# Layer-2 self-attention: both score products for four heads at once, in a ring of bank pairs

## The edit

The second score product is issued for four heads, and both products share a ring of three pairs of banks (0 to 5): an operation takes two pairs, and each pair is released as soon as its half of the maxima or exponentials is done. Other units alternate between banks 7 and 6, before or behind the second product of a slot; only one key and one query projection stand ahead of the slots. The attention products of a group run in one slot. The softmax sums are picked into 16 columns, inverted there, widened by ScalarE, turned by TensorE and multiplied in on VectorE. Loads are signalled in two parts, the reciprocal deviations of batch 0 stand ahead of the clears of two buffers, and semaphores are cleared by ranges at the end of each stage, in the whole kernel.

```diff
-        for s in sems:
-            nc.gpsimd.sem_clear(s)
+        nums = sorted(s.num for s in sems)
+        for n in nums:
+            if n - 1 not in nums:
+                last = n
+                while last + 1 in nums:
+                    last += 1
+                nc.gpsimd.sem_clear(range(n, last + 1))
...
-    SLOTS = ITEMS + 11
+    AHEAD = 7
+    SLOTS = ITEMS + 15
+    TILE = (0, 3, 2, 1)
+    CHUNK = (1, 0, 3, 2)
...
-        pT = k.sb("probs_T", [P, 4, 2, T], st)
+        pT = k.sb("probs_T", [P, 8, 2, T], st)
...
-        inv = k.sb("inv_sum", [P, 2, T], st)
-        oT = k.sb("attended_T", [P, GR, T], st)
+        inv = k.sb("inv_sum", [P, 2, HG * TT], st)
+        wide = k.sb("inv_sum_wide", [P, T], st)
+        sum_rows = spread[:, :].rearrange("p (h d) -> p h d", d=32)[:, :, 0]
+        oT = k.sb("attended_T", [P, 2, GR, T], st)
...
+            if b < B and s in (0, 4, 8):
+                return [("key", b, s // 4 + 1, 7)]
+            if b + 1 < B and s == 12:
+                return [("key", b + 1, 0, 7)]
+            if b < B and s in (2, 6):
+                return [("value", b, s // 4, 7)]
+            if s in (10, 14):
+                turn = [("turn", b + 1, 0, 6)] if s == 10 and b + 1 < B else []
+                last = 6 if b == B and s == 14 else 7
+                return turn + ([("out", b - 1, s // 4 - 2, last)] if 1 <= b <= B else [])
+            if b + 1 < B and s == 11:
+                return [("turn", b + 1, 1, 7)]
+            return []
+
+        def behind(n):
+            b, s = n // PER, n % PER
+            if b < B and s in (1, 5, 9):
+                return [("query", b, s // 4 + 1, 6)]
+            if b + 1 < B and s == 13:
+                return [("query", b + 1, 0, 6)]
+            if s % 4 == 2 and 0 <= n - 6 < ITEMS:
+                return [("max", b, (n - 6) // 4, 6)]
+            if attend_at(n) is not None:
+                return [("pick", b, attend_at(n), 7)]
+            if attend_at(n - 1) is not None:
+                return [("spread", b, attend_at(n - 1), 6)]
+            return []
...
+        def pair_banks(o, j):
+            first = 2 * ((2 * o + j) % 3)
+            return slice(first, first + 2)
...
-                for w in (wq, wk, wv, wo, block_mask, spread, *k.stage_rows):
+                for w in (wk, wq):
+                    sp.dma_start(w.dst[:, :, :], w.src[:, :, :]).then_inc(keys_loaded, 16)
+                for w in (block_mask, wv, *k.stage_rows, spread, wo):
...
                         pe.wait_ge(sums_copied, i + 1)
-                        pe.matmul(ps[:, bank, :], spread[:, :], ou[:, i % 2, :], start=True,
-                                  stop=True).then_inc(sums_spread, 1)
+                        for t in range(TT):
+                            last = pe.matmul(ps[:, bank, HG * t:HG * t + HG], ou[:, i % 2, t * P:(t + 1) * P], sum_rows,
+                                             start=True, stop=True)
+                        last.then_inc(sums_picked, 1)
+                    elif kind == "spread":
+                        pe.wait_ge(inverse_copied, i + 1)
+                        for t in range(TT):
+                            last = pe.transpose(ps[:, bank, t * P:(t + 1) * P], wide[:, t * P:(t + 1) * P],
+                                                k.ident[:, :])
+                        last.then_inc(sums_spread, 1)
...
+                def pair_emptied(o, j):
+                    before = 2 * o + j - 3
+                    if before < 0:
+                        return
+                    kind, i = op_at(before // 2)
+                    pe.wait_ge(maxed if kind == "score" else exped, 2 * i + before % 2 + 1)
...
-                    if n:
-                        pe.wait_ge(maxed, n)
+                    for j in range(2):
+                        pair_emptied(o, j)
                     for h in range(HG):
...
                     pe.wait_ge(max_added, q + 1)
-                    if n:
-                        pe.wait_ge(exped, n)
-                    for i in range(2):
...
-                def attend(q, c):
-                    b, g, a = q // GR, q % GR, 4 * q + 3 - c
-                    pe.wait_ge(cut, 2 * a + 2)
...
+                    for j in range(2):
+                        pair_emptied(o, j)
                     for h in range(HG):
...
+                def attend(q):
+                    b, g = q // GR, q % GR
+                    if g == 0:
+                        pe.wait_ge(v_made, 2 * (b + 1))
+                    for i, c in ((2, 3), (0, 1), (1, 0), (3, 2)):
+                        if i >= 2:
+                            pe.wait_ge(cut, 2 * (4 * q + i) + 2)
+                        for h in range(HG):
...
-                pe.wait_ge(loaded, LOADS)
+                before = {7: ("turn", 0, 0), 6: ("turn", 0, 1)}
                 unit("turn", 0, 0, 7)
                 unit("turn", 0, 1, 6)
...
+                pe.wait_ge(keys_loaded, 32)
+                unit("key", 0, 0, 5)
+                unit("query", 0, 0, 4)
                 for n in range(SLOTS):
-                    first, second = units_at(n)
                     if n < ITEMS:
                         score(n)
-                    for u in first:
-                        emptied(*before)
-                        unit(*u, 7)
-                        before = u
-                    if n == 5:
-                        pe.wait_ge(v_made, 2)
-                    if score_T_at(n):
-                        score_T(*score_T_at(n), 0)
-                    if attend_at(n):
-                        attend(*attend_at(n))
-                    if score_T_at(n):
-                        score_T(*score_T_at(n), 1)
-                    for u in second:
-                        emptied(*before)
-                        unit(*u, 7)
-                        before = u
+                    if n == 1:
+                        pe.wait_ge(loaded, LOADS)
+                    for kind, b, i, bank in between(n):
+                        emptied(*before[bank])
+                        unit(kind, b, i, bank)
+                        before[bank] = (kind, b, i)
+                    if attend_at(n) is not None:
+                        emptied(*before[6])
+                        attend(attend_at(n))
+                        before[6] = ("attend", 0, attend_at(n))
+                    if score_T_at(n) is not None:
+                        score_T(score_T_at(n))
+                    for kind, b, i, bank in behind(n):
+                        emptied(*before[bank])
+                        unit(kind, b, i, bank)
+                        before[bank] = (kind, b, i)
...
+                batch_rstd(0)
...
-                batch_rstd(0)
...
+                        dve.reciprocal(inv[:, i % 2, :], ps[:, bank, 0:HG * TT]).then_inc(inverted, 1)
...
-                        dve.reciprocal(inv[:, i % 2, :], ps[:, bank, :]).then_inc(inverted, 1)
...
+                        dve.tensor_tensor(oT[:, i // GR % 2, i % GR, :], ou[:, i % 2, :], ps[:, bank, :],
+                                          ALU.mult).then_inc(shared, 1)
...
+                def row_max(n):
+                    b, g, t, o = n // PER, n % PER // TT, TILE[n % TT], score_op(n)
+                    dve.wait_ge(scored, n + 1)
+                    if b and n % TT == 0:
+                        dve.wait_ge(max_turned, GR * (b - 1) + g + 1)
+                    for j in range(2):
+                        banks = pair_banks(o, j)
+                        dve.tensor_tensor(ps[:, banks, 0:P], ps[:, banks, 0:P],
+                                          block_mask[:, :].unsqueeze(1).to_broadcast([P, 2, P]),
+                                          ALU.add).then_inc(masked, 1)
+                        dve.wait_ge(masked, 2 * n + j + 1)
+                        dve.tensor_reduce(
+                            top[:, t, g * P:(g + 1) * P].rearrange("p (h d) -> p h d", d=32)[
+                                :, 2 * j:2 * j + 2, 16:17],
+                            ps[:, banks, 0:T - t * P], AX.X, ALU.max, negate=True).then_inc(maxed, 1)
```

More of the change, by code:

```diff
@@ L1722, in l2_attn @@
         ps = k.ps
         x = lambda b, t: k.x[:, TT * b + t, :]
-        def units_at(n):
-            b, s = n // PER, n % PER
[L1728 to L1756, removed]
+        def score_T_at(n):
+            m = n - AHEAD
+            return m if 0 <= m < ITEMS else None
@@ new lines, in attend_at, with between @@
+        def attend_at(n):
+            q = (n - 11) // 4
+            return q if n % 4 == 3 and 0 <= q < NG else None
+        def between(n):
+            b, s = n // PER, n % PER
+            if b < B and s in (0, 4, 8):
[11 more added lines that the diff above has]
+            return []
@@ new lines, in score_op, with score_T_op, op_at @@
+        def score_op(n):
+            return n + max(0, n - AHEAD)
+        def score_T_op(m):
+            return m + min(m + AHEAD + 1, ITEMS)
+        def op_at(o):
+            if o < AHEAD:
```

(129 more changed lines are left out.)

69 lines of the change are left out of this document (35 added, 34 removed).

## What the kernel has to compute

```python
x = x + _L2_attn_ref(_layernorm(x), Wq, bq, Wk, bk, Wv, bv, Wo, bo, attn_scale)   # x: (4, 512, 256)

def _L2_attn_ref(x, Wq, bq, Wk, bk, Wv, bv, Wo, bo, attn_scale):   # 16 heads of 16
    q, k, v = (x @ W.T + b, each reshaped to (B, T, 16, 16))
    scores = jnp.einsum('bqhd,bkhd->bhqk', q, k) * attn_scale[0]
    # _chunk_mask: qb, kb are the starts of the chunks of 64
    masked = (qb >= kb) & (idx[None, :] - idx[:, None] - 2 * (kb - qb) >= 1)
    scores = jnp.where(masked, -jnp.inf, scores)
    attn = jax.nn.softmax(scores, axis=-1)
    out = jnp.einsum('bhqk,bkhd->bqhd', attn, v).reshape(B, T, C)
    return out @ Wo.T + bo
```

## Where the time went without the edit

| | before |
|---|---|
| time, median of 3 (lowest, highest) | 4185.76 us (4181.42, 4192.54) |
| the profiled execution, and its span | 4151.07 us, 4149.3 us |
| mean granted TensorE clock | 0.909 |
| slots of this stage, first score to last attention product | 1606.95 to 2041.3 us |
| TensorE busy, 1590 to 2060 us | 396.6 of 470 us |
| VectorE, ScalarE, GpSimd busy there | 235.2, 112.6, 123.7 us |
| TensorE waiting for the full-width reciprocal, 1590 to 2060 us | 4.0 + 3.9 + 2.7 = 10.6 us |
| mean of one full-width reciprocal | 3349 ns, 16 of them |

### Profiler output for the unedited kernel

One profiled execution on the slowest core, in us unless ns is written; L12 is line 12 of the kernel. 1 busy time (PEld: TensorE's weight loads), 2 busy tenths in 40 slices (PEclk: granted clock), 3 DMA queues, 4 the chain that ended last, 5 costly groups with the idle time before them and its releaser, 6 DMA issues. The chain is left out here.

```text
span 4149.3 us, 51536 instructions
## 1 busy us (share of the span) xinstructions
PE 3610.8 (87%) x17482; PEld 2138.9 (52%) x17482; DVE 2194.2 (53%) x5071; ACT 1391.1 (34%) x2991; POOL 1387.4 (33%) x1992
## 2 busy tenths in 40 slices
PE   7898879899999876888798999997995879995996
PEld 5675665455545573333344455555672434444663
DVE  5374354564644684555356566665233356665443
ACT  3243104343433561222144444442231134441221
POOL 2142332332423362322253544542213144443011
PEclk9999879999999886888699999998898789997998
DMA  2001000000000000000000000002221000005121
GB/s 95 1 1 59 14 30 15 1 1 1 1 1 1 12 1 22 1 1 1 34 13 1 1 1 1 1 1 84 91 81 39 0 27 1 1 1 209 54 69 61
DMA packets 49123, 106.62 MB, mean 26 GB/s; under 512 B 6564, under 2 KB 38692, under 8 KB 46692
## 3 DMA queue, kind: packets, MB, share of 16 engines
q1 hardware_dynamic: 42724, 86.53, 5.8%
q0 software_dynamic: 6144, 16.79, 1.3%
HBM read 74.72 MB, written 28.57 MB: 25 GB/s over the span
## 5 line engine op out<-in xcount | busy, mean ns | idle before, releaser
L2578 POOL TENSOR_SCALAR probs<-probs,inv_sum 128x512 f32<-128x512 f32 x640 | 435.0, 693 | 966.7 <-DVE inv_sum L2699 966.4
L2536 ACT ACTIVATE probs<-psum_banks,neg_max 128x576 f32<-128x576 f32 x640 | 468.5, 737 | 712.9 <-DVE neg_max L2778 711.1
L2778 DVE TENSOR_REDUCE neg_max<-psum_banks 128x1 f32<-128x576 f32 x640 | 455.1, 753 | 192.8 <-PE psum_banks L2411 186.2
L2411 PE MATMUL psum_banks<-keys_T,queries_T 64*128 64x288 f32 x2560 | 408.4, 439 | 40.0 <-ACT probs L2536 27.8
L2708 DVE COPY probs_T<-psum_banks 128x512 f32<-128x512 f32 x640 | 409.4, 681 | 20.0 <-PE psum_banks L2340 20.0
L2411 PEld LDWEIGHTS psum_banks<-keys_T,queries_T 64*128 64x128 f32 x2560 | 226.0, 190 | 268.6 <-ACT probs L2536 161.1
L2340 PE MATMUL psum_banks<-ident,probs 128*128 128x128 f32 x2560 | 353.1, 281 | 3.2 <-POOL probs L2578 2.3
L2340 PEld LDWEIGHTS psum_banks<-ident,probs 128*128 128x128 f32 x2560 | 277.5, 142 | 130.7 <-POOL probs L2578 73.4
L2370 PE MATMUL psum_banks<-probs_T,values 128*64 128x512 f32 x1280 | 307.3, 604 | 2.2 <-issue 2.2
L4279 PE MATMUL psum_banks<-w_L_experts_up,sorted_T 128*128 x552 | 255.7, 600 | 0.4 <-issue 0.3
L4215 POOL DMA_INDIRECT normed<-expert_outputs,row_index x64 | 65.6, 1025 | 416.2 <-DMA expert_outputs<-expert_rows 397.9
(11 more groups left out here) (523 smaller groups left out, 6336.6 us busy)
## 6 DMA issues: line engine op xcount, KB each, us to landing
expert_outputs<-expert_rows SPq DMA_DIRECT2D x92, 128.0 KB, 1.7
group_normed_T<-sorted_rows SPq DMA_DIRECT2D x20, 512.0 KB, 4.1
w_L_experts_down<-in_L_experts_down SPq DMA_DIRECT2D x2, 4096.0 KB, 34.1
row_vectors<-in_rows SPq DMA_DIRECT2D x1, 5120.0 KB, 35.3
sorted_rows<-zero_rows SPq DMA_DIRECT2D x4, 1024.0 KB, 9.2
w_L_xattn_Wkv<-in_L_xattn_Wkv SPq DMA_DIRECT2D x2, 2048.0 KB, 8.8
w_L_experts_up<-in_L_experts_up SPq DMA_DIRECT2D x1, 4096.0 KB, 12.5
x_res<-in_x SPq DMA_DIRECT2D x4, 512.0 KB, 7.0
```

Of the source, the lines that this page charges most:

```text
L2411: last = pe.matmul(k.ps[:, 2 * h + a, 0:HALF], qT[r, b % 2, j, t * P:(t + 1) * P], kT[r, j, k0:k0 + HALF], start=True, stop=True)
L2536: act.activation(prob[:, g % PB, h * w:(h + 1) * w].rearrange("p (a n) -> p a n", a=2), k.ps[:, 2 * h:2 * h + 2, 0:HALF], ACT.Exp, bias=nm ...
L2578: pool.tensor_scalar(w, w, inv[:, g % 4, h:h + 1], 1.0, ALU.mult, ALU.mult).then_inc(shared, 1)
L2778: dve.tensor_reduce(nmax[:, g % 4, h:h + 1], k.ps[:, 2 * h:2 * h + 2, 0:HALF], AX.XY, ALU.max, negate=True).then_inc(maxed, 1)
```

## Measured

Change in run time: -3.1%.

The changed kernel takes 4057.38 us (median of 4, 4056.27 to 4060.77) against 4186.12 us: a ratio of 0.9693, 95% interval 0.9676 to 0.971, 129 us less. The profiled execution took 4056.98 us, its span is 4055.3 us, its mean granted clock 0.923. A stage here runs from its own first statistics row to that of the next.

The account below looks back on a forecast made before the run. The prediction took TensorE to bound this stage and summed 59 + 20 + 16 + 4 + 12 - 5 = 106 us less, giving about 4080 us, between 4040 and 4120.

Parts of the forecast that it names:

- TensorE bounds the stage: In this stage TensorE was called the limit: busy 85.42 of the 100 us from 1660 to 1760.
- never gets the full clock: Claim that TensorE is never granted its full clock in the 100 us from 1660 to 1760.
- VectorE's masks and maxima, cut in halves: Counted against the gain, with longer lag: about 5 us on VectorE, which has room (57.73 of 100 us busy).
- Four heads in the time of two, 59 us off the end: Transposed score product issued for four heads: 130.8 - 71.7 = 59 us off TensorE, nearly all off the end.
- The ring and the two unit banks give back 20 of 37 us of waits: TensorE's waits on score banks (11.6), exponentials (14.7) and reciprocals (10.6): about 20 of these 37 us come back.
- the 10.6 for the reciprocal: TensorE's idle time on the 3.35 us reciprocals, counted within the 37 us of waits.
- The small reciprocal is worth the waits in front of the unit bank: Reciprocals shrink from 512 to 16 columns; TensorE's 10.6 us idle on them counted in the 37 us of waits.
- The start, 16 us: At the stage's start: reciprocal deviations before clears (5.26 us) and an earlier first score, together about 16 us less.
- The end, 4 us: At the stage's end the last inverse and output product save about 4 us.
- The clears, 1 us a stage, 12 us: Range clears of semaphores shorten twelve stage ends, perhaps 1 us each, 12 us in all.
- The strongest opposite case, a clock that sinks to 0.66: Fourfold calls make TensorE wait each slot, clock sinks to 0.66, stage still ends at 4190 us; not faster: 0.04 plus 0.02.

## Looking back

### Why the direction and the size came out, and which terms were wrong

**Main cause.** No single part makes the 129 us. This stage became 105 us shorter (487.9 to 382.9 us), and the runs cut that into three steps. The first and largest, 61 us, is the new schedule without the ring and without the fourfold calls. A kernel with the old banks, the old releases and two-head calls, but with all the rest of the change (order of units and of tiles, the attention products of a group in one slot, two unit banks, turned sums, new start, range clears), had a stage of 427.0 us. TensorE did about the same work at full clock as before, in 363.5 us at a granted clock of 0.87 instead of 401.9 us at 0.78, and stood idle 63.5 us instead of 86.1: 38 of the 61 us are busy time and 23 are waits. Undone in the changed kernel, the new start is worth 9.9 us of stage and the range clears 2.8; the other 48 no run takes apart. The second step is the ring, 31 us in the stage (427.0 to 396.0; 18 by the ratios of whole times, 26.5 by the medians). The third is the fourfold calls, 13 us (396.0 to 382.9; 18 by the medians). Outside this stage the range clears took 26 us off the barriers, and 105 + 26 = 131 us stand against 129 measured.

**TensorE bounds the stage: right.** It is busy 83% of the stage after. That it never gets the full clock was read into a mean of 0.88: from 1660 to 1695 us, within that very stretch, the kernel before was granted 1.00. VectorE's masks and maxima, cut in halves, took 54.5 + 105.7 us after 44.4 + 95.5, yet VectorE was busy less in all (218.6 us, 238.5 before), as its reciprocals fell from 53.6 us to 4.1. What the halves cost by themselves wasn't tried.

**Four heads in the time of two, 59 us off the end: wrong.** This product's busy time did shrink by 72 us, in part by the clock, but with two heads at a time again around the slot's unit the kernel took 4075.59 us, only 18 us more (13 in the stage). The step took the two groups of rows as time that adds. In part they overlap, in the kernel before for 16.5 us: the second half of a two-head call runs beside the next score, in other rows of the array. With two heads at a time again TensorE was busy only 29.5 us more. It also stood idle 16.4 us less; a call in halves can start when one pair is free, and the waits on score banks fell from 41.5 to 8.6 us. The Trainium skill, in "TensorE: Matmul & The Clock Gate", section "The mechanism", says that each 32x32 tile of the array can hold weights of its own and that products on such tiles overlap; the trace agrees, two products of one source line and four of another starting 0.02 us apart, 0.70 us each.

**The ring and the two unit banks give back 20 of 37 us of waits: the size nearly came, but by luck, as the waits were others.** TensorE's idle time fell by 21 us, from 86.1 to 65.2. But the waits on score banks, which the ring was to cut, rose from 26.3 to 41.5 us. The waits that went stood in front of the one unit bank, about 30 us of which the sum had counted only the 10.6 for the reciprocal, and for masked probabilities (10.2 to 0.8 us). Taking the ring away cost 26.5 us by the medians, through busy time at a lower clock (347.1 us at 0.90 to 363.5 at 0.87) and 14.6 us of idle time. Making units wait for both unit banks cost 4 us, 7 in the stage: what emptied the waits there was the order of the units more than the second bank.

**The small reciprocal is worth the waits in front of the unit bank: right only beside the rest.** Put into the kernel before by itself, the turned sums lost 39 us (4228.26 against 4189.49): the wait for the maxima in the one unit bank grew to 41.6 us, though other waits shrank, and the clock was 0.75. Taken out of the changed kernel they cost 54 us; taken out together with the fourfold calls, 10 us more than those alone. The fourfold calls need a slot without long holds: with wide sums they are slower (4111.20 us) than two heads at a time (4086.05).

**The start, 16 us: right for the projections, wrong for the reciprocal deviations.** The old start cost 12.6 us, 9.9 of it in the stage. The 5.26 us for moving the reciprocal deviations ahead of the clears were paid back in full: the normalization then ran beside GpSimd's clears, took 6.28 us instead of 1.38, and ended 9.6 us into the stage instead of 8.5.

**The end, 4 us: right.** From the last attention product to the next stage 22.1 us became 15.4, 2 of them the barrier.

**The clears, 1 us a stage, 12 us: mis-sized.** With single clears the kernel took 4089.36 us, 32 more; the waits at twelve barriers of the traces differ by 27.8 us, mostly 2 to 3 us each.

**The strongest opposite case, a clock that sinks to 0.66: the clock went the other way,** 0.98 in the last full 90 us of slots and 0.88 over the stage; only in the last 44 us of slots was it 0.69, as before. That gain, about 41 us by the estimate from the stage's means, stood nowhere in the sum. That the total fell into the range is luck in part: the missing clock term and the clears set too small made up for 59 us that were mostly not there.

**Still open.** The order of the units was never put into the kernel before by itself. The 48 us of the first step hold it together with the order of the tiles, the gathered attention products with their eight buffers of probabilities, the second unit bank and the turned sums (3 us of stage with two-head calls), and taking 9.9 and 2.8 off assumes that these parts add, as others didn't. Why the clock was granted higher isn't settled by these runs either: the kernel before, with TensorE busy 82% of its stage, had 0.78, and the changed kernel with the sums at full width, busy 75%, had 0.86.

### What to carry to other kernels

Before a saving on the busiest engine is taken from a group's busy time, see in the timeline whether its instructions run beside those of another group, and whether halves can start earlier than the whole. Judge a schedule by busy time times granted clock as well as by busy time: here a new schedule with about the same work was 38 us less busy. Add up every wait in front of a shared bank before saying what it costs: the reciprocal was 10.6 of about 30 us. And test parts together as well as alone: the turned sums were a loss in the old schedule, nearly nothing with two-head calls, and 54 us with four.

### What the runs showed of the hardware

Clearing semaphores one by one costs about 28 us over twelve barriers, by VectorE's waits there, against clearing them by ranges. At the end of this stage, which has 36 of them, the wait was 3.87 us with single clears and 1.40 with ranges; by that a single clear costs about 2.47 / 36 = 0.07 us, an estimate. VectorE's normalization of four 128x256 tiles took 6.28 us beside GpSimd's clears, which are writes alone, and 1.38 us without. The Trainium skill, in "SBUF — State Buffer", section "Who interferes with whom", names the pair of ports that both engines share and says that, where VectorE works in a mode that takes both ports, whichever engine comes first holds the pair for its whole instruction and the other is blocked. The trace agrees: the first of the four tiles began 0.16 us after the clear of 1.80 us and took 5.24 us, until the next clear, of 3.51 us, had ended too. Two heads' products and four heads' took the same time (0.92 and 0.93 us at 384 columns in the kernel before). The granted clock over the stage moved between 0.75 and 0.91 among eleven kernels that compute the same.
